# Normalising the transposed input of a graph network with row statistics sent through DRAM

**Profile.** The page is one execution under the profiler, slowest core; times in us unless marked ns, Lnnn a source line. Parts: engine busy times, 40 slices in busy tenths (PEclk is TensorE's granted clock), DMA queues, the critical chain, the costliest instruction groups (busy, mean ns, idle before and its releaser), DMA issues. The chain is left out here.

```text
span 622.2 us, 12907 instructions
## 1 busy us (share of the span) xinstructions
PE 590.3 (95%) x3936; PEld 517.9 (83%) x3936; DVE 492.6 (79%) x2046; ACT 369.7 (59%) x733; POOL 337.5 (54%) x249
## 2 busy tenths in 40 slices
PE   8999999999999999999999999999999998999990
PEld 6788778686879797979798989898989887998890
DVE  7978898998899898989898989898988855644330
ACT  5644537365758584948484848484857554554450
POOL 2000505133458655858776776767585844555775
PEclk9999999999999999999999999999999998999996
DMA  8619131325566996665657565567656756666863
GB/s 293 208 53 325 45 113 56 111 64 176 142 173 149 308 273 179 149 184 127 177 151 207 126 190 143 148 166 176 168 128 168 218 133 167 151 144 155 220 103 42
DMA packets 85861, 99.72 MB, mean 160 GB/s; under 512 B 7521, under 2 KB 62561, under 8 KB 85473
## 3 DMA queue, kind: packets, MB, share of 16 engines
q1 hardware_dynamic: 64064, 82.37, 42.9%
q0 software_dynamic: 21728, 16.53, 17.2%
HBM read 74.95 MB, written 30.39 MB: 169 GB/s over the span
## 5 line engine op out<-in xcount | busy, mean ns | idle before, releaser
L1043 POOL DMA_INDIRECT routed<-row,at_u x112 | 128.8, 1150 | 143.9 <-DVE at_u L1253 111.6
L1008 POOL DMA_INDIRECT out<-y_t,xt x88 | 146.3, 1662 | 96.5 <-DMA out<-y_t,xt 62.8
L569 PE MATMUL C<-cv_h,w_hi 128*128 128x256 f32 (+1 forms) x432 | 129.5, 300 | 3.0 <-ACT tz L921 1.5
L571 PE MATMUL C<-cv_h,w_lo 128*128 128x256 f32 (+1 forms) x432 | 123.9, 287 | 0.0
L570 PE MATMUL C<-cv_l,w_hi 128*128 128x256 f32 (+1 forms) x432 | 123.9, 287 | 0.0
L569 PEld LDWEIGHTS C<-cv_h,w_hi 128*128 128x128 f32 x432 | 82.2, 190 | 6.5 <-issue 2.8
L570 PEld LDWEIGHTS C<-cv_l,w_hi 128*128 128x128 f32 x432 | 82.0, 190 | 1.0
L571 PEld LDWEIGHTS C<-cv_h,w_lo 128*128 128x128 f32 x432 | 82.0, 190 | 0.7
L748 PE MATMUL G<-ex,msg_t 128*128 128x512 f32 x128 | 58.2, 597 | 1.7 <-ACT gh L940 1.7
L650 PE MATMUL Y<-w_t,ge 128*128 128x128 f32 x424 | 56.5, 277 | 0.0
L650 PEld LDWEIGHTS Y<-w_t,ge 128*128 128x128 f32 x424 | 52.3, 193 | 3.1 <-issue 2.6
(11 more groups left out here) (275 smaller groups left out, 1630.2 us busy)
## 6 DMA issues: line engine op xcount, KB each, us to landing
w_t<-w_all SPq DMA_DIRECT2D x63, 392.0 KB, 3.8
adj<-adj_t SPq DMA_DIRECT2D x16, 1024.0 KB, 5.7
xt<-routed SPq DMA_DIRECT2D x63, 144.0 KB, 2.4
wd<-w_all SPq DMA_DIRECT2D x11, 392.0 KB, 4.6
x_ln<-x SPq DMA_DIRECT2D x16, 256.0 KB
x_res<-x_t SPq DMA_DIRECT2D x16, 256.0 KB, 6.0
out<-x SPq DMA_DIRECT2D x15, 256.0 KB
w_all<-w_s SPq DMA_DIRECT2D x1, 3136.0 KB, 9.8
```

The source lines that it names most:

```text
L569: pe.matmul(psum, hi(w), rhs_h, start=start, stop=False)
L571: return pe.matmul(psum, lo(w), rhs_h, start=False, stop=stop)
L1008: nc.gpsimd.indirect_dma_start(out=out, out_offset=bass.IndirectOffsetOnAxis(ap=xt[j][:, t, R_ID:R_ID + 1].bitcast(U32), axis=0), in_=y_t[ ...
L1043: nc.gpsimd.indirect_dma_start(out=routed, out_offset=bass.IndirectOffsetOnAxis(ap=ats_u[d % 2][:, n:n + 1], axis=0), in_=rows[d % 2][:, n ...
```

**Timings so far.**

| what | value |
|---|---|
| time, median of 3 runs | 633.5 us (625.53 to 636.63) |
| the profiled execution | 623.99 us, span 622.2 us |
| TensorE matmul busy | 590.3 us (95%), 3936 matmuls |
| VectorE busy | 492.6 us (79%) |
| ScalarE busy | 369.7 us (59%) |
| GpSimd busy | 337.5 us (54%) |
| mean granted TensorE clock | 0.985 |

**Task.**

```python
x = x + gnn(layernorm(x), adj, ...)
x = x + ffn(layernorm(x), ...)      # top 2 of 8 experts, 128 -> 256 -> 128

def gnn(x, mask, ...):              # x here is the normalised input
    xc = transpose(x, (0, 2, 1))
    h = relu(bn(conv1d(xc, conv1_w, 0)))             # one tap
    h = bn(conv1d(h, conv2_w, 8))                    # 17 taps
    x_conv = transpose(relu(h + xc), (0, 2, 1))
    s = x @ w_se.T + b_se                            # 3 columns
    dist = sq[:, :, None] + sq[:, None, :] - 2.0 * s @ s.T
    A = exp(-dist) * mask
    x_nmp = A @ relu(x @ w_msg.T + b_msg)
    gi = concat(x_conv, x_nmp) @ w_ih.T + b_ih
    gh = x @ w_hh.T + b_hh
    r = sigmoid(gi_r + gh_r); z = sigmoid(gi_z + gh_z)
    n = tanh(gi_n + r * gh_n)
    return (1.0 - z) * n + z * x
```

**Patch.** The transposed input is no longer made by TensorE, except for graph 0. The means and roots of the next graph are stored to a small DRAM tensor `row_stats` and read back broadcast to all 128 partitions (`stats_b`). VectorE subtracts and multiplies them on the host-transposed input `x_res`, which now has two buffers and is loaded one turn ahead. `x_ln` is laid out so that a partition holds four neighbouring nodes. ScalarE instead of VectorE makes the high halves of the convolution's operands, and one full copy `s_h` of the distances' operand instead of three partial ones.

```diff
-            sp.dma_start(x_ln[:], x_v[1]).then_inc(x_ln_loaded, 16)
+            sp.dma_start(x_ln[:], x_p[1]).then_inc(x_ln_loaded, 16)
+            for g in range(2):
+                sp.dma_start(x_res[g][:], x_t[g]).then_inc(x_res_loaded, 16)
...
+                if tail and more:
+                    sp.wait_ge(x1T_half, g)
+                    sp.dma_start(x_res[(g + 1) % 2][:], x_t[g + 1]).then_inc(x_res_loaded, 16)
...
-                    sp.wait_ge(xl_ready, g + 2)
-                    sp.dma_start(x_ln[:], x_v[g + 2]).then_inc(x_ln_loaded, 16)
+                    sp.wait_ge(ln1_step, 3 * (g + 1) + 1)
+                    sp.dma_start(x_ln[:], x_p[g + 2]).then_inc(x_ln_loaded, 16)
+                if more:
+
+                    sp.wait_ge(mean_set, g + 1)
+                    sp.dma_start(row_stats_v[0], mean_x[:]).then_inc(stats_out, 16)
+                    sp.dma_start(row_stats_v[1], rs[:, NT:2 * NT]).then_inc(stats_out, 16)
+                    if tail:
+                        sp.wait_ge(x_normal, g)
+                    sp.wait_ge(stats_out, 32 * (g + 1))
+                    sp.dma_start(stats_b[:].rearrange("p s n -> p (s n)"),
+                                 row_stats.rearrange("s n -> (s n)").unsqueeze(0).broadcast_to([P, 2 * NODES])).then_inc(
+                                     stats_in, 16)
...
-                sp.dma_start(x_res[:], x_t[g]).then_inc(x_res_loaded, 16)
...
                 product(G0[:], HH + 2, xlT_h[:], xlT_l[:]).then_inc(pe_hn, 1)
-                if more:
-                    pe.wait_ge(xl_ready, g + 2)
-                    transposes(M, flat(xl)).then_inc(pe_xT, 1)
                 tile_a(2)
...
             def turned_hi(graph):
-                act.wait_ge(pe_xT, graph + 1)
-                nc.scalar.copy(xlT_h[:], M[:]).then_inc(xlT_hi, 1)
+                if graph == 0:
+                    act.wait_ge(pe_xT, 1)
+                    nc.scalar.copy(xlT_h[:], M[:]).then_inc(xlT_hi, 1)
+                else:
+                    act.wait_ge(pe_hn, graph)
+                    act.wait_ge(x_normal, graph)
+                    nc.scalar.copy(xlT_h[:], xlTs[graph % 2][:]).then_inc(xlT_hi, 1)
...
+                act.wait_ge(h1_f32, g + 1)
+                nc.scalar.copy(cv_h[:, 2, :], h1[:, 1:PADDED:2]).then_inc(odd_hi, 1)
...
-                nc.scalar.copy(u_s[0:96, :], s_f[0:96, :])
-                nc.scalar.copy(v_s[0:64, :], s_f[0:64, :])
-                nc.scalar.copy(v_s[96:P, :], s_f[96:P, :]).then_inc(uv_hi, 1)
+                if tail:
+                    act.wait_ge(uv_split, g)
+                nc.scalar.copy(s_h[:], s_f[:]).then_inc(uv_hi, 1)
+                act.wait_ge(diff_f32, g + 1)
+                nc.scalar.copy(cv_h[:, 0:2, :], diff[:]).then_inc(diff_hi, 1)
...
-                act.wait_ge(xlT_split, g + 1)
-                if tail:
-                    act.wait_ge(gru_step, 2 * d + 1)
-                nc.scalar.copy(xlT[:], M[:]).then_inc(xlT_f32, 1)
+                if is_graph(g, 0):
+                    act.wait_ge(xlT_split, 1)
+                    nc.scalar.copy(xlTs[0][:], M[:]).then_inc(xlT_f32, 1)
...
-                if more:
-                    turned_hi(g + 1)
                 act.wait_ge(xc_pre, g + 1)
                 nc.scalar.activation(xc_h[:], xc[:], ACT.Relu).then_inc(xc_hi, 1)
                 tile_gelu(2)
                 tile_turned(3)
+                if more:
+                    turned_hi(g + 1)
...
+            def means(graph):
+                if graph > 1:
+                    dve.wait_ge(stats_out, 32 * (graph - 1))
+                nc.vector.tensor_copy(mean_x[:], mv[:, 1, :, 0]).then_inc(mean_set, 1)
+
+            def centre(graph):
+                dve.wait_ge(stats_in, 16 * graph)
+                dve.wait_ge(x_res_loaded, 16 * graph + 16)
+                nc.vector.tensor_tensor(xlTs[graph % 2][:], x_res[graph % 2][:], stats_b[:, 0, :],
+                                        ALU.subtract).then_inc(x_centred, 1)
+
+            def scale(graph):
+                dve.wait_ge(x_centred, graph)
+                nc.vector.tensor_tensor(xlTs[graph % 2][:], xlTs[graph % 2][:], stats_b[:, 1, :],
+                                        ALU.mult).then_inc(x_normal, 1)
...
                 if tail:
                     shift(d)
+                if more:
+                    means(g + 1)
                 tile_weigh(0)
-                if more:
-                    normalize_x(g + 1)
...
+                if more:
+                    centre(g + 1)
                 if more and not is_graph(g, GRAPHS - 2):
                     statistics_x(g + 2)
                 if more:
-                    split_lo(g + 1)
+                    scale(g + 1)
                 tile_weigh(1)
...
+                if more:
+                    split_lo(g + 1)
                 dve.wait_ge(nmp_hi, g + 1)
                 nc.vector.tensor_tensor(nm_l, G0[:], nm_h.bitcast(F32), ALU.subtract).then_inc(nmp_split, 1)
```

More of the change, by code:

```diff
@@ L162, in pad_rows, with gnn_moe @@
     return r
-def gnn_moe(nc, x, x_t, adj_t, weights, vectors, consts, pads, routed, w_all, out):
+def gnn_moe(nc, x, x_t, adj_t, weights, vectors, consts, pads, routed, w_all, row_stats, out):
     x_v = x.rearrange("g (t p) d -> g p t d", p=P)
+    x_p = x.rearrange("g (p t) d -> g p t d", t=NT)
+    row_stats_v = row_stats.rearrange("s (p t) -> s p t", t=NT)
     adj_v = adj_t.rearrange("g (t p) n -> g p t n", p=P)
@@ L219, in gnn_moe @@
         x_ln = sb("x_ln", [P, NT, P])
-        x_res = sb("x_res", [P, NODES])
+        x_res = [sb(f"x_res{i}", [P, NODES]) for i in range(2)]
+        mean_x = sb("mean_x", [P, NT])
+        stats_b = sb("stats_b", [P, 2, NODES])
         adj = sb("adj", [P, NT, NODES])
@@ L230, in gnn_moe @@
         xl = sb("xl", [P, NT, P])
-        xlT = sb("xlT", [P, NODES])
+        xlTs = [sb(f"xlT{i}", [P, NODES]) for i in range(2)]
         xlT_h = sb("xlT_h", [P, NODES], F32R)
@@ L237, in gnn_moe @@
         cv_l = sb("cv_l", [P, 3, PADDED // 2], F32R)
+        s_h = sb("s_h", [P, NODES], F32R)
         u_s = sb("u_s", [P, NODES], F32R)
@@ L355, in gnn_moe @@
         root_step = sem("root_step")
+        mean_set, stats_out, stats_in, x_centred, x_normal = map(
+            sem, ("mean_set", "stats_out", "stats_in", "x_centred", "x_normal"))
         tab_step, xd_hi, xd_split = map(sem, ("tab_step", "xd_hi", "xd_split"))
@@ L705, in iteration @@
                 pe.wait_ge(msg_f32, g + 1)
-                pe.wait_ge(xlT_f32, g + 1)
+                if is_graph(g, 0):
+                    pe.wait_ge(xlT_f32, 1)
                 transposes(M, msg_f).then_inc(pe_msgT, 1)
@@ L1095, in w_lo_part @@
                                         ALU.subtract).then_inc(w_lo_done[name], 1)
[L1097 to L1100, removed]
             def stack(tile, src, pattern, a=0, b=P):
-                return nc.vector.scalar_tensor_tensor(out=tile[a:b, :], in0=tile[a:b, :].bitcast(F32),
+                return nc.vector.scalar_tensor_tensor(out=tile[a:b, :], in0=s_h[a:b, :].bitcast(F32),
                                                       scalar=cst[a:b, pattern:pattern + 1], in1=src[a:b, :],
@@ L1147, in roots @@
                     dve.wait_ge(ln1_step, 3 * g + 6)
+                    if g > 0:
+                        dve.wait_ge(stats_out, 32 * g)
                 nc.vector.tensor_scalar(root.bitcast(I32), ve[:, a:b].bitcast(I32), -0.5, float(ROOT_MAGIC), ALU.mult,
@@ L1174, in normalize_x @@
             def normalize_x(graph):
-                if graph == 0:
-                    dve.wait_ge(rstd, 1)
+                dve.wait_ge(rstd, 1)
                 for t in range(NT):
@@ L1183, in split_lo @@
                 dve.wait_ge(xlT_hi, graph + 1)
-                nc.vector.tensor_tensor(xlT_l[:], M[:], xlT_h[:].bitcast(F32), ALU.subtract).then_inc(xlT_split, 1)
+                src = M if graph == 0 else xlTs[graph % 2]
+                nc.vector.tensor_tensor(xlT_l[:], src[:], xlT_h[:].bitcast(F32), ALU.subtract).then_inc(xlT_split, 1)
+            def means(graph):
[11 more added lines that the diff above has]
+                                        ALU.mult).then_inc(x_normal, 1)
             def router_steps(d):
@@ L1326, in operands_lo @@
                 stack(u_s, s_f, C_DU, 0, 96)
+                dve.wait_ge(diff_hi, g + 1)
+                nc.vector.tensor_tensor(cv_l[:, 0:2, :], diff[:], cv_h[:, 0:2, :].bitcast(F32),
+                                        ALU.subtract).then_inc(diff_split, 1)
                 stack(v_s, s_f, C_DV, 0, 64)
@@ L1385, in first @@
             def first(g):
-                dve.wait_ge(h1_f32, g + 1)
-                split(h1[:, 1:PADDED:2], cv_h[:, 2, :], cv_l[:, 2, :], odd_hi, odd_split, g)
+                dve.wait_ge(odd_hi, g + 1)
+                nc.vector.tensor_tensor(cv_l[:, 2, :], h1[:, 1:PADDED:2], cv_h[:, 2, :].bitcast(F32),
+                                        ALU.subtract).then_inc(odd_split, 1)
```

(13 more changed lines are left out.)

**Predicted.** The prediction took TensorE to bound the kernel: 633.5 us, less 9 us for sixty transposes, plus 12 us of new wait (0.8 us per graph), gives 636.5 us. It predicted 636 us, 621 to 650 in 8 of 10 cases.

**After the run.** The kernel now needs 8.9% more time.

The changed kernel takes 679.15 us (675.88 to 683.3, ten runs) against 627.5 us (621.06 to 636.63, ten runs) for the kernel before on the same chips: a ratio of 1.089, interval 1.084 to 1.094. The profiled execution has a span of 678.5 us, where that of the kernel before has 622.2 us. That is 56.3 us more, against about 3 us forecast.

What follows compares the result with a forecast made beforehand.

Steps and rivals of the forecast that it cites:

- how late the broadcast comes: At VectorE's new subtraction: up to 1.4 us too late, less perhaps 0.7 us because the roots are reached sooner.
- The trip: Means to broadcast landed, through DRAM: 2 to 3 us for stores, 4.3 us for the broadcast, 6.3 to 7.3 us.
- The room: From roots done, about 356.3 us, to VectorE at the new subtraction's place, about 362.2 us: 5.9 us.
- 0.4 us for the passes: VectorE's subtraction, scaling and split, 0.69 us each, add 0.4 us ahead of the messages' low half.
- 0.1 us of slack: Messages' low half before its TensorE product: 0.7 us of slack, 0.1 after the 0.6 us saving per graph.
- An expected head start: VectorE and ScalarE reach the roots sooner, taking perhaps 0.7 us off the broadcast's lateness.
- a single deadline of TensorE: TensorE's product at 370.71 us needs the messages' low half, ended at 369.98; 0.8 us new wait per graph.
- The saving: TensorE loses four input transposes per graph, 0.15 us each: 0.6 us per graph, 9 us over fifteen graphs.
- TensorE bounds the kernel: Where the change acts, TensorE is at 90% or more in all but a few of forty slices.
- ScalarE's part alone moves nothing: ScalarE loses two copies net; neither it nor VectorE is the limit, so less work there buys little by itself.
- the danger is the round trip to DRAM: Late in each graph's turn, stores and a 512 KB broadcast precede VectorE's subtraction; 12 us of new wait counted.
- The sign of the forecast: Whole kernel: 636 us predicted against 633.5; faster by over 2%: 0.07, within 2%: 0.66, slower by over 2%: 0.27.

**Why the prediction was wrong.**

The main cause of the outcome is VectorE's wait for the means and roots on their way through DRAM: 58.3 us in fifteen turns, 3.9 us each, with VectorE's queue standing behind it. With the same kernel and the same transfers, but nobody waiting for them, the time was 635.0 us, a ratio of 1.012 to the kernel before instead of 1.089; with only the two small stores left out ahead of the broadcast it was 627.5 us, a ratio of 1.002.

The sum of the 56.3 us between the two profiled executions: TensorE's idle time grew from 31.9 to 75.0 us, which is 43.1. Its busy time grew by 13.2, although 60 transposes had gone: the same 3876 matmuls take 587.9 us when the wait is gone, so 15.6 us of the 603.5 us come with the wait.

- **The step that failed: how late the broadcast comes.** The forecast had it at most 1.4 us behind VectorE; it came 3.9 us behind on average (2.4 to 7.0 us). Both sides of that difference were off.
  - The trip was undersized. The forecast took 2 to 3 us for the stores and 4.3 us for the broadcast, 6.3 to 7.3 us from means to arrival. In the changed kernel's trace it was 8.2 us in the median of fifteen turns (7.2 to 11.5): 3.5 us from the means set to the broadcast's issue and 4.9 us from there to VectorE's next instruction. The two latencies add, because the broadcast is issued only when the written data have landed; SyncE waits 35.9 us for that in fourteen turns. The Trainium skill, "DMA: Bandwidth & Descriptors", under "Anatomy of one DMA — SWDGE (gpsimd) path", gives a fixed part of about 2 us for a transfer through the path by GpSimd, and puts most of it down to the receipt of the last write. The stores here go by SyncE and carry 2 KB each; in the median the first landed after 1.6 us and the second after 3.1 us, so one lies below that figure and one above. No run here shows the parts of that time.
  - The room was oversized. The forecast read 5.9 us from the roots to the place of the subtraction, in the kernel before. In that stretch stood the four normalising instructions, 1.03 us from their start to that of the next one, which the change removes. Less them it is 4.9 us, and the median measured in the changed kernel is 4.85 us.
  - With 3.9 us in place of at most 1.4, the forecast's own terms (0.4 us for the passes, 0.1 us of slack) give 4.2 us per graph, 63 us, and less the 9 us saved 54 us: an estimate near the 51.7 us measured, though the terms below missed as well.
- **An expected head start came in a few turns only.** It was assumed that VectorE and ScalarE, with less to do, would reach the roots 0.7 us sooner. From the last instruction of the graph before to the scaled mean (`nb`), turns 2 to 4 took 0.5 to 0.7 us less than before. With expert tiles the kernel before took 10.3 to 10.5 us and the changed one 11.1 to 11.3, 0.7 us more. The kernel before with ScalarE's part of the change alone took 11.1 to 11.4 us there too, so it comes with that part: in one such turn VectorE idled 1.83 us for ScalarE's copy `xT_h` of an expert tile, where it had idled 0.49 us in a turn of the kernel before.
- **What stands behind the wait.** The forecast set the delay against a single deadline of TensorE and did not follow the rest of VectorE's queue. In the changed kernel TensorE waits in four places behind the stopped VectorE, 46.5 us in all: 12.4 for a tile's weighing, 12.3 for the router's sums, 12.2 for the low half of the convolved operand, 9.6 for that of the messages. Before, all these together were 1.1 us. That is 3.0 us more per turn, less than the 3.9 us that VectorE waits: one delay that arrives in pieces, so the single deadline did not make the sum too small. But it hid the remedy. With subtraction and scaling moved behind the router's choice and the same round trip, the kernel took 643.7 us (ratio 1.020), and VectorE's wait was 0.6 us.
- **The clock was left out.** The forecast had no term for it. After idling 2.0 us of the six from 270 to 276 us, TensorE ran at the lower of its two levels, and products of 512 columns came 0.43 us apart instead of 0.24 us. The Trainium skill, "TensorE: Matmul & The Clock Gate", under "What's actually happening", describes a gate that passes 4 of 8 pulses in its lower state and is set by how busy TensorE has recently been; the trace agrees on that level, with 0.50 granted from 278 to 280 us. The mean granted clock fell from 0.985 to 0.968. An estimate from these means: 12 us of full clock more were withheld than before, idle time included. What that cost is not shown: of the executions of the changed kernel one took 675.88 us at a mean of 0.958 and another 683.3 us at 0.965.
- **The saving was oversized.** The forecast took 0.6 us for four transposes, their busy time of 6.6 us over eleven graphs. A turn without them and without the wait is only 0.3 to 0.4 us shorter (26.6 against 26.9 us in the first graphs, 31.6 against 31.9 us with expert tiles), the rest of the change included. In the first graphs a part went into a wait that stood behind them: TensorE's wait for `gh`, made by ScalarE, grew from 1.7 to 3.9 us in five turns.
- **What was right**: that TensorE bounds the kernel, that ScalarE's part alone moves nothing (ratio 0.999 when it is done alone), and that the danger is the round trip to DRAM ahead of VectorE's subtraction. The sign of the forecast, slightly slower, was right, its size was off by a factor of more than ten.

Left open: how much of the broadcast's 4.9 us is due to the adjacency load of 1 MB issued right behind it. Without the stores the broadcast landed in 3.8 us, but that load then also left 2.4 to 2.7 us behind it instead of 0.4 us; about 1.1 of the 3.9 us are at stake at most. And why the kernel in which the broadcast goes to an unread tile is at 1.012 (1.002 to 1.023) and the one that leaves out the stores at 1.002 (0.997 to 1.007), if they differ at all: the intervals overlap. TensorE waits longer for rows of expert tiles in the first (15.7 against 6.6 us), and SyncE, which issues these loads, waits 38.1 us for landed stores there. That the one follows from the other was not tried, and SyncE's waiting alone doesn't decide it: in the changed kernel it is 35.9 us, and TensorE waits only 4.7 us for such rows.

**What to carry to other kernels.**

A value that goes through DRAM to reach all partitions costs two landings end to end, 8.2 us in this kernel for 4 KB. Before giving a few transposes of 0.15 us each to such a trip, set its whole length against the time until the first instruction that needs it, and take off that time what the change itself removes from the stretch. Where the producer can't come earlier, ask for the value behind all work that doesn't need it.

**What the runs showed of the hardware.**

Two stores of 2 KB in a row, in pieces of 16 bytes, held the next transfer back by 3.1 us in the median from the issue of the second (1.6 to 6.0 us). Where the stores were left out, the broadcast of 512 KB landed in 3.8 us instead of 4.9; the adjacency load behind it also left later there, and the two were not separated. The issue of one ordinary load of 256 KB (`x_res`) held SyncE for 6.72 us in one turn of the changed kernel, where it mostly takes 0.35 us:

```profile
210.49 0.35 SPq L504 DMA_DIRECT2D x_res<-x_t  x1
...
237.55 0.59 SPq L545 DMA_DIRECT2D routed<-pads  x1
238.18 0.58 SPq L546 DMA_DIRECT2D out<-pads  x1
246.19 6.72 SPq L504 DMA_DIRECT2D x_res<-x_t  x1
```

Two transfers of 2160 and 1920 KB had been issued 8 us earlier. The kernel before shows it too, with 4.93 us for a load of expert rows at the same place, where turn 7 begins. It is that turn whose length varies most between the kernels; the two can only be set side by side, no run took them apart:

| kernel | longest issue near the start of turn 7, us | turn 7, us |
|---|---|---|
| before | 4.93 | 32.6 |
| ScalarE's part alone | 5.89 | 33.3 |
| changed | 6.72 | 37.1 |
| changed, the stores left out | 7.68 | 35.4 |
| changed, the broadcast to an unread tile | 9.60 | 34.8 |
| changed, subtraction and scaling behind the router's choice | 11.28 | 42.5 |
